# A graph kernel with loops of four batches, split gather tables, a transposed edge table and a second load of the residual

**Profiler page.** The page is one execution under the profiler, slowest core; times in us unless marked ns, Lnnn a source line. Parts: engine busy times, 40 slices in busy tenths (PEclk is TensorE's granted clock), DMA queues, the critical chain, the costliest instruction groups (busy, mean ns, idle before and its releaser), DMA issues. The chain is left out here.

```text
span 3549.8 us, 69729 instructions
## 1 busy us (share of the span) xinstructions
PE 3135.3 (88%) x22651; PEld 2915.0 (82%) x22651; DVE 2247.0 (63%) x5287; ACT 1661.8 (47%) x2794; POOL 2005.2 (56%) x1972
## 2 busy tenths in 40 slices
PE   3666588887999999999999999788699999999997
PEld 2444488887999888988898889777699999999997
DVE  5666467765656555655565555466477777777776
ACT  0000133332433333433333333344388888888887
POOL 4556455553555555545555555344477777777774
PEclk7888899998999999999999999899899999999999
DMA  5877645555665556555655565255656666666653
GB/s 144 233 231 241 193 126 149 148 143 170 191 195 183 176 178 191 179 176 178 193 172 177 180 191 178 77 164 166 151 136 164 153 160 161 158 162 161 157 161 108
DMA packets 293646, 599.56 MB, mean 169 GB/s; under 512 B 89162, under 2 KB 167376, under 8 KB 293456
## 3 DMA queue, kind: packets, MB, share of 16 engines
q0 software_dynamic: 73696, 257.08, 29.0%
q10 hardware_dynamic: 94864, 192.70, 14.9%
q1 hardware_dynamic: 124896, 147.06, 14.2%
HBM read 403.50 MB, written 193.18 MB: 168 GB/s over the span
## 5 line engine op out<-in xcount | busy, mean ns | idle before, releaser
L860 ACT ACTIVATE d_hT_hi<-d_psH 128x512 fp32r<-128x512 f32 x392 | 234.7, 599 | 778.4 <-PE d_psH L146 778.4
L789 POOL DMA_INDIRECT d_pq<-pq_tab,d_slot x392 | 398.6, 1017 | 202.3 <-issue 164.7
L797 POOL TENSOR_TENSOR d_xb<-d_pq,d_x 128x1024 f32<-128x1024 f32 x98 | 234.2, 2390 | 474.5 <-DVE d_zs L900 474.5
L1169 POOL DMA_INDIRECT f_ag<-agg_tab,f_slot x392 | 398.9, 1018 | 168.5 <-issue 154.2
L889 DVE SCALAR_TENSOR_TENSOR d_hT_lo<-d_psH,d_hT_hi 128x512 fp32r<-128x512 f32 x392 | 269.9, 688 | 231.1 <-ACT d_hT_hi L860 230.1
L143 PE MATMUL d_psZ<-w2r_hi,d_hT_hi 128*128 128x256 f32 x1568 | 393.7, 283 | 0.0
L144 PE MATMUL d_psZ<-w2r_lo,d_hT_hi 128*128 128x256 f32 x1568 | 393.5, 283 | 0.0
L143 PE MATMUL d_psH<-d_xT_hi,w1r_hi 128*128 128x512 f32 x784 | 350.1, 447 | 0.0
L900 DVE TENSOR_TENSOR d_zs<-d_psZ,d_xb 128x512 f32<-128x512 f32 x196 | 135.5, 691 | 307.6 <-PE d_psZ L146 306.2
L144 PE MATMUL d_psH<-d_xT_lo,w1r_hi 128*128 128x512 f32 x784 | 314.9, 402 | 0.0
L144 PEld LDWEIGHTS d_psZ<-w2r_lo,d_hT_hi 128*128 128x128 f32 x1568 | 296.1, 189 | 8.2
(11 more groups left out here) (192 smaller groups left out, 9426.6 us busy)
## 6 DMA issues: line engine op xcount, KB each, us to landing
d_x<-in_x SPq DMA_DIRECT2D x98, 512.0 KB
x_tab<-d_x ACTq DMA_DIRECT2D x98, 512.0 KB, 5.7
f_x<-x_tab SPq DMA_DIRECT2D x98, 512.0 KB
out_rows<-f_o ACTq DMA_DIRECT2D x98, 512.0 KB, 3.4
p_tab<-e_p ACTq DMA_DIRECT2D x49, 512.0 KB
pq_tab<-e_p ACTq DMA_DIRECT2D x49, 512.0 KB
e_line<-in_dst_line SPq DMA_DIRECT2D x144, 128.5 KB
xs_tab<-e_xs ACTq DMA_DIRECT2D x49, 256.0 KB, 3.5
```

The lines of the kernel that those rows point to most:

```text
L789: pool.indirect_dma_start(out=pq[u][:, j, :], out_offset=None, in_=pq_tab, in_offset=at(slot[u][:, j:j + 1]), bounds_check=bound, oob_is_e ...
L797: pool.tensor_tensor(xb[u][:], pq[u][:, :, HID:HID + D], x[u][:], ALU.add).then_inc(xb_ok, 1)
L860: act.activation(hT[0][u][:, m, :], psH[m % 2][:], ACT.Relu).then_inc(h_hi, 1)
L1169: pool.indirect_dma_start(out=ag[u][:, j, :], out_offset=None, in_=agg_tab, in_offset=at(slot[u][:, j:j + 1]), bounds_check=bound, oob_is_ ...
```

**Old kernel.**

| what | value |
| --- | --- |
| median of three runs | 3548.33 us (3534.36 to 3550.67) |
| profiled execution, own time | 3551.58 us |
| profiled execution, span | 3549.8 us |
| PE busy | 3135.3 us, 88% |
| DVE busy | 2247.0 us, 63% |
| ACT busy | 1661.8 us, 47% |
| POOL busy | 2005.2 us, 56% |
| DMA moved | 599.56 MB, mean 169 GB/s |

**Task.**

```python
deg = segment_sum(ones(E), dst, N); inv_deg = 1.0 / maximum(deg, 1.0)
def sage(h, Wl, b, Wr):
    agg = segment_sum(h[src], dst, N) * inv_deg[:, None]
    return agg @ Wl.T + b + h @ Wr.T
h = relu(sage(x, W1l, b1, W1r))          # 256 -> 512
x = layernorm(x + sage(h, W2l, b2, W2r)) # 512 -> 256
e = relu(raw @ W_e1.T + b_e1) @ W_e2.T + b_e2
msg = relu(x[src] + (e * (polarity + 0.01)) @ W_le.T + b_le)
aggr = segment_sum(msg, dst, N)
hn = norm((x + aggr) @ W_g1.T + b_g1) * ln_g + ln_b
x = layernorm(x + relu(hn) @ W_g2.T + b_g2)
```

**Change tried.** Every loop body now unrolls four items instead of eight. The table that held the gathered source rows is written transposed, after TensorE's transposes and a copy by ScalarE, and edge1 loads it so. The joint table of p and q2 is split: p1_tab is stored once, not twice, q2_tab holds q2 alone, and dense1 gathers from each. Many rings of two in edge0, edge1 and dense1 become rings of four, and lags change. dense2 has four copies of x1 instead of eight and loads x1 a second time, into four buffers, for the residual. The lines below are the diff's own; `@@` lines name the function.

```diff
-TURN = 8
...
+TURN = [4]
...
-        xs_tab = dram("xs_tab", (EPAD, D))
+        xT_tab = dram("xT_tab", (D, EPAD))
         p1_tab = dram("p1_tab", (EPAD + 1, HID))
-        pq_tab = dram("pq_tab", (EPAD + 1, HID + D))
+        q2_tab = dram("q2_tab", (EPAD + 1, D))
...
+def edge_cols(tab, k, u):
+
+    return tab[:, bass.ds((TURN[0] * k + u) * BATCH, BATCH)].rearrange("(c p) n -> p c n", p=P)
...
@@ edge0 (first edge pass)
-        idx = ring(2, "idx", [P, T, 4], I32)
-        line = ring(2, "line", [P, BATCH + 1], I32)
-        xs = ring(2, "xs", [P, T, D])
-        keep = ring(2, "keep", [P, BATCH])
+        idx = ring(4, "idx", [P, T, 4], I32)
+        line = ring(4, "line", [P, BATCH + 1], I32)
+        xs = ring(4, "xs", [P, T, D])
+        xT = ring(4, "xT", [P, KD, BATCH])
+        keep = ring(4, "keep", [P, BATCH])
...
-            pipelined(pe, NB, [(p, 4), (turn_rank, 2), (turn_x, 1)])
+            pipelined(pe, NB, [(turn_x, 0), (turn_rank, 1), (p, 4)])
...
+            def keep_xT(k, u):
+                act.wait_ge(x_ps, upto(k, u))
+                act.wait_ge(s_ok, upto(k, u, 4, KD))
+                act.wait_ge(xT_out[u], landed(k, u, 1, ring=4))
+                act.activation(xT[u][:], ps_x[u][:].rearrange("p (c n) -> p c n", c=KD),
+                               ACT.Identity).then_inc(xT_ok, 1)
...
+                act.dma_start(edge_cols(xT_tab, k, u), xT[u][:]).then_inc(xT_out[u], 16)
...
-                act.dma_start(by_part(item_rows(xs_tab, k, u, BATCH)), xs[u][:]).then_inc(xs_out[u], 16)
...
                 act.dma_start(by_part(item_rows(p1_tab, k, u, BATCH)), p1[u][:]).then_inc(p1_out[u], 16)
-                act.dma_start(by_part(item_rows(pq_tab[:, 0:HID], k, u, BATCH)), p1[u][:]).then_inc(p1_out[u], 16)
...
-                                           data1=ps_x[u][:, c * BATCH:(c + 1) * BATCH], initial=start,
+                                           data1=xT[u][:, c, :], initial=start,
...
-            pipelined(dve, NB, [(rows, 5), (scan, 2), (ranks, 1), (lo, 3)])
+            pipelined(dve, NB, [(ranks, 1), (scan, 2), (inverse, 2), (lo, 3), (rows, 5)])
...
@@ edge1 (second edge pass)
-        xs = ring(2, "xs", [P, T, D])
-        pg = ring(2, "pg", [P, T, HID])
+        x = ring(4, "x", [P, KD, BATCH])
+        pg = ring(4, "pg", [P, T, HID])
...
+                sp.dma_start(x[u][:], edge_cols(xT_tab, k, u)).then_inc(x_in[u], 16)
...
-            pipelined(pool, NB, [(gather_slot, 0), (gather_p1, 0)])
+            pipelined(pool, NB, [(gather_slot, 0), (gather_p1, 1)])
...
-            pipelined(pe, NB, [(q, 8), (turn_p, 2), (turn_x, 1), (h, 2)])
+            pipelined(pe, NB, [(turn_p, 1), (h, 1), (q, 4)])
...
-                act.activation(xT[0][u][:], ps_x[:].rearrange("p (c n) -> p c n", c=KD),
-                               ACT.Identity).then_inc(x_hi, 1)
+                act.activation(xT[0][u][:], x[u][:], ACT.Identity).then_inc(x_hi, 1)
...
-            pipelined(act, NB, [(store_q2, 9), (relu, 4), (x_hi_, 2), (s_hi_, 6)])
+            pipelined(act, NB, [(x_hi_, 0), (relu, 1), (s_hi_, 3), (store_q2, 6)])
...
-            pipelined(dve, NB, [(x_lo_, 0), (rows, 6), (s_lo_, 4), (keeps, 2), (scan, 2)])
+            pipelined(dve, NB, [(x_lo_, 0), (keeps, 1), (scan, 2), (s_lo_, 3), (rows, 5)])
...
@@ dense1 (first dense stage)
-        pq = ring(4, "pq", [P, J, HID + D])
+        pg = ring(4, "pg", [P, J, HID])
+        qg = ring(4, "qg", ROWS)
...
-        zs = ring(2, "zs", ROWS)
+        zs = ring(4, "zs", ROWS)
...
+            def gather_q2(k, u):
+                pool.wait_ge(slot_in[u], landed(k, u, ring=4))
                 pool.wait_ge(xb_ok, upto(k, u, 4))
                 for j in range(J):
                     pool.sem_inc(waited, 1)
-                    pool.indirect_dma_start(out=pq[u][:, j, :], out_offset=None, in_=pq_tab,
+                    pool.indirect_dma_start(out=qg[u][:, j, :], out_offset=None, in_=q2_tab,
                                             in_offset=at(slot[u][:, j:j + 1]),
...
-            pipelined(pool, NG, [(gather, 0), (add_x, 2), (root, 4)])
+            pipelined(pool, NG, [(gather_p1, 0), (add_x, 2), (gather_q2, 0), (root, 4)])
...
-            pipelined(act, NG, [(relu((0, 1)), 1), (norm, 3), (x_hi, 0), (store_x1, 3), (relu((2, 3)), 1)])
+            pipelined(act, NG, [(relu((0, 1)), 1), (norm, 4), (x_hi, 0), (store_x1, 4), (relu((2, 3)), 1)])
...
@@ dense2 (last stage)
-        x1 = ring(8, "x1", ROWS)
+        x1 = ring(4, "x1", ROWS)
+        x1b = ring(4, "x1b", ROWS)
...
             def load_x1(k, u):
-                sp.wait_ge(summed["o"], upto(k, u, 8, 2))
+                sp.wait_ge(y_ps, upto(k, u, 4))
                 sp.dma_start(flat(x1[u]), rows(x1_v, k, u)).then_inc(x1_in[u], 16)
 
-            pipelined(sp, NG, [(load_x1, 4), (load_slot, 2)])
+            def load_again(k, u):
+                sp.wait_ge(summed["o"], upto(k, u, 4, 2))
+                sp.dma_start(flat(x1b[u]), rows(x1_v, k, u)).then_inc(res_in[u], 16)
+
+            pipelined(sp, NG, [(load_slot, 0), (load_x1, 0), (load_again, 6)])
...
                     dve.tensor_tensor(os_[u][:, j:j + 2, :], psO[:].rearrange("p (j d) -> p j d", j=J)[:, j:j + 2, :],
-                                      x1[u][:, j:j + 2, :], ALU.add).then_inc(summed["o"], 1)
+                                      x1b[u][:, j:j + 2, :], ALU.add).then_inc(summed["o"], 1)
```

More of the change, by code:

```diff
@@ L45, in ring @@
     def ring(self, name, n):
-        return [self.sem(f"{name}{u}") for u in range(n)] * (TURN // n)
+        return [self.sem(f"{name}{u}") for u in range(n)] * (TURN[0] // n)
     def two(self, name):
@@ L53, in clear, with tools @@
         self.nc.all_engine_barrier()
-def tools(nc, ctx, prefix):
+def tools(nc, ctx, prefix, turn=4):
+    TURN[0] = turn
     def sb(name, shape, dt=F32):
@@ L62, in ring @@
     def ring(n, name, shape, dt=F32):
-        return [sb(f"{name}{u}", shape, dt) for u in range(n)] * (TURN // n)
+        return [sb(f"{name}{u}", shape, dt) for u in range(n)] * (turn // n)
     def ps(name, width=512):
@@ L81, in pipelined @@
     top = max(lag for _, lag in stages)
-    head = TURN * (-(-top // TURN) + 1)
-    tail = head + (n - head) // TURN * TURN
+    head = TURN[0] * (-(-top // TURN[0]) + 1)
+    tail = head + (n - head) // TURN[0] * TURN[0]
     def peeled(steps):
@@ L88, in peeled @@
                 if 0 <= i - lag < n:
-                    stage((i - lag) // TURN, (i - lag) % TURN)
+                    stage((i - lag) // TURN[0], (i - lag) % TURN[0])
     peeled(range(head))
-    with eng.Fori(head // TURN, tail // TURN) as turn:
-        for i in range(TURN):
+    with eng.Fori(head // TURN[0], tail // TURN[0]) as turn:
+        for i in range(TURN[0]):
             for stage, lag in stages:
-                stage(turn + (i - lag) // TURN, (i - lag) % TURN)
+                stage(turn + (i - lag) // TURN[0], (i - lag) % TURN[0])
     peeled(range(tail, n + top))
 def item(k, u):
-    return TURN * k + u if isinstance(k, int) else None
+    return TURN[0] * k + u if isinstance(k, int) else None
 def upto(k, u, back=0, per=1, part=None):
@@ L108, in upto @@
     if isinstance(k, int):
-        return max(per * (TURN * k + u - back) + part, 0) if TURN * k + u >= back else 0
-    return per * TURN * k + per * (u - back) + part
+        return max(per * (TURN[0] * k + u - back) + part, 0) if TURN[0] * k + u >= back else 0
+    return per * TURN[0] * k + per * (u - back) + part
 def landed(k, u, before=0, n=1, ring=2):
-    value = TURN // ring * k + u // ring - before + 1
+    value = TURN[0] // ring * k + u // ring - before + 1
     return 16 * n * (max(value, 0) if isinstance(k, int) else value)
@@ L370, in edge0 @@
         sem = S.sem
-        idx = ring(2, "idx", [P, T, 4], I32)
-        line = ring(2, "line", [P, BATCH + 1], I32)
-        xs = ring(2, "xs", [P, T, D])
-        keep = ring(2, "keep", [P, BATCH])
+        idx = ring(4, "idx", [P, T, 4], I32)
[3 more added lines that the diff above has]
+        keep = ring(4, "keep", [P, BATCH])
         ones = sb("ones", [P, BATCH])
         rank = ring(2, "rank", [P, BATCH])
-        sT = ring(2, "sT", [P, KD, BATCH])
+        sT = ring(4, "sT", [P, KD, BATCH])
         sT_r = [ring(2, "sT_hi", [P, KD, BATCH], F32R), ring(2, "sT_lo", [P, KD, BATCH], F32R)]
-        inv = ring(2, "inv", [P, T])
+        inv = ring(4, "inv", [P, T])
         p1 = ring(2, "p1", [P, T, HID])
-        ps_x = [ps("ps_x0"), ps("ps_x1")] * (TURN // 2)
+        ps_x = [ps("ps_x0"), ps("ps_x1")] * (TURN[0] // 2)
         ps_r = ps("ps_r")
-        ps_p = [ps("ps_p0", T * HID), ps("ps_p1", T * HID)] * (TURN // 2)
-        idx_in, line_in, xs_in = S.two("idx_in"), S.two("line_in"), S.two("xs_in")
-        slot_put, xs_out, p1_out = S.two("slot_put"), S.two("xs_out"), S.two("p1_out")
+        ps_p = [ps("ps_p0", T * HID), ps("ps_p1", T * HID)] * (TURN[0] // 2)
```

(88 more changed lines are left out.)

126 lines of the change are left out of this document (64 added, 62 removed).

**Predicted.** It took no engine as full in the first edge pass, PE busy 332 of 391 us in the second, and PE as the dense stage's bound, POOL after the change. 3548 - 45 - 60 + 60 + 15, about 3518; predicted 3520 us, range 3465 to 3575.

**After the run.** Run time went down by 3.4%.

The changed kernel takes 3423.06 us (median of four runs, 3417.07 to 3423.85); the kernel before, in the same comparison, 3549.45 us. The ratio is 0.9656, with a 95% interval of 0.9627 to 0.9685: faster by 3.4%. The profiled execution has a span of 3421.4 us, that of the kernel before 3549.8.

What follows compares the result with a forecast made beforehand.

Steps and rivals of the forecast that it cites:

- First edge pass: First edge pass: one of two 512 KB stores dropped and four buffers, POOL needing some 276 us; 310 us, 45 us less.
- Second edge pass: Second edge pass: x transposes leave PE and four buffers hide most waits for gathered rows; 60 us less.
- The transposes of x that leave PE: Second edge pass: 4 of 60 matmuls a batch leave PE, 22 us of the 60 us gain.
- The other step: Second edge pass: four buffers hide most of the 62.9 us waited for gathered rows, 38 us of the gain.
- Loops of four: All stages: doubled back edges hide behind POOL in the first dense stage, and cost perhaps 15 us elsewhere.
- First dense stage: First dense stage: a second gather set, 563 us, exceeds POOL's 504 us idle; POOL sets the period, some 60 us more.
- The second load of the residual: Last stage: loading 512 KB more a group, with four groups of lead, should cost nothing.

**Why the prediction was wrong.**

It said 3520 us, in a range of 3465 to 3575, and the kernel took 3423.06 us. The direction was right, and the gain was over four times as large as said: 126 us (3549.45 less 3423.06) and not 28.

The main cause of the gain is in the two edge passes: buffers four deep, and in the second pass the gather of the p1 rows moved one batch behind the gather of the slots that it needs. Those steps alone, put into the kernel before with loops of four, took the first pass from 376 to 314 us and the second from 420 to 353 us. In the first pass the index load also got a step of its own, which no run separates from the depth. With the edge rings of the changed kernel set back to two the kernel took 3611.8 us, slower than before.

By stage, the forecast was short by 43 us in the first dense stage (where shorter loops gained what it had as a cost), 29 in the second edge pass, 16 in the first and 12 in what it had put down for loops elsewhere.

- **First edge pass, said 45 us less, measured 61.** Right in kind: GpSimd's issue of gathers and scatters sets the pace. The pass was put at 310 us and took 313, but this is in part luck. The forecast took 194 us busy and a gap of 0.42 us before each of 196 DMAs, 276 us; measured are 228 us busy and gaps of 0.3 us, 286 us. The old pass was read as 355 us from a window that left out its start; up to the next pass it took 374, 19 us more, and this is where the gain was cut short. The gain was also put down in part to the dropped store. With rings of four the pass took 311 us with the second store still there. With the new order and tables the store isn't free: 341 us with it, 317 without.
- **Second edge pass, said 60 us less, measured 89.** Its window by eye was short too, 391 us for a pass of 420, so that the level, 391 less 60, fell on the measured 331 us by luck. The transposes of x that leave PE were put at 22 us, and the changed kernel's PE is busy 21 us less there than in one that keeps them. The other step was mis-sized: 38 us of waits for p1 rows were to come back. PE's idle time in the pass fell by 52 us, from 58 to 5, and the matmuls that stayed took 12 us less, at a granted clock of 0.99 and not 0.97, for which the forecast had no term. And it put the waits down to four buffers, which alone gave nothing (426 us): GpSimd, in order, asked for slot rows and stood still until they landed, 76 us in all, before it could gather p1. With that gather one batch later, and nothing else changed, the pass took 353 us.
- **Loops of four, said 15 us more, measured 53 us less.** This step failed, in its sign. The forecast took the 32.8 us that PE lost in nine gaps as a price per back edge, to be paid twice as often: behind GpSimd in the dense stage, for 15 us elsewhere. The gaps belong to the long body of the dense stage: with loops of four alone in all stages but the last they were gone, the instruction queue moved 11 packets in that stage and not 101, and the stage fell from 1439 to 1386 us. PE's granted clock also stopped dipping (0.85 and 0.91 in the two 14 us slices at a gap, 1.00 without). Elsewhere no cost shows: 376 and 420 us for the edge passes, where bodies of eight took 374 and 420, and 1000 us for the last stage with bodies of four or of eight.
- **First dense stage, said 60 us more, measured 17 more.** Right in kind: eight gathers a group make GpSimd the bound. With the table joined again the stage took 1387 us, and with the split 1458, 14.67 us a group against 13.93: the split costs 71 us. Both sizes behind the 60 us were too high: the second set of gathers was priced at 563 us and took 488 (385 busy, 103 of gaps), and GpSimd's idle time behind DVE, 504 us in the old stage, is 443 us (410 and 33) in the stage without gaps and with the joint table. The difference of the measured two, 45 us, leaves 26 of the 71 untraced. The larger fault was to set the cost against the old 1439 us, with the gaps in it: the 53 us that shorter loops give hid most of it.
- **The second load of the residual, said to be free.** So it was in the rows: the last stage took 1000 us with it and, with eight copies and no second load, 1000 us, though DMA rose from 0.58 to 0.76 of the time. The whole kernel took 3423.1 us either way, in two comparisons; by the ratios to the kernel before (0.9656 with it, 0.9615 without) a cost of up to 0.4% stays open.

Set side by side, the steps are -53 us for the loops, +71 for the split in the dense stage, -61 and -89 for the edge passes as a whole: -132 us, beside 128 us between the spans. The kernel with loops of four, deep edge rings and the later gather, and none of the new tables, took 3372.7 us (ratio 0.9487), less than the whole change: the split costs the dense stage 71 us, and the two edge passes of the changed kernel take 23 us less (644 and 667) than those of this one. What loops of eight would do in the changed kernel, whose dense stage is bound by GpSimd, wasn't tried.

**What to carry to other kernels.**

An in-order queue that issues a gather and then the gather that needs its result stands still until the first has landed; move the second a batch back, and give the rings the depth for it. Here the second edge pass took 420 us before, 426 with depth alone, 353 with depth and the later gather, and 470 in the changed kernel with shallow rings; the later gather alone, in the old order with rings of two, wasn't tried. Before doubling the indirect DMAs of a stage, add their issue time to what that engine already does in a period: 1.3 us each, so eight a group are 10.4 us, beside 3.7 us of GpSimd's sums and powers (2.4, 1.0 and 0.2), over the 13.9 us that PE needed, and the joined table would have been 49 us faster. And where an engine's gaps come once per loop body and are named issue, look at the instruction queue and at the body's length before pricing them per back edge. Last, read a stage's time between marks of the work itself: windows by eye left 48 us of the two edge passes out of the forecast's base.

**What the runs showed of the hardware.**

A gap of 3.5 us at the back edge of a long body costs nearly 6 us of stage time (53 us over nine gaps): PE's granted clock, 1.00 ahead of it, is 0.85 in the 14 us slice with the gap and 0.91 in the next, so part of the work in both ran at 1.2 and not at 2.4 GHz. The instruction queue tells whether bodies are fetched anew: in the first dense stage 101 packets with bodies of eight groups, 11 with bodies of four, for the same matmuls. In that stage an indirect DMA keeps GpSimd busy as long for a third of the row as for all of it: 1016 ns for the 2 KB part and 1002 ns for the 1 KB part, 1017 ns for the 3 KB row.
